# Scaling the routed rows on another engine, with the first stage and the filling of empty rows laid out anew

## What was changed

In the steps, slot 9's two scalings of `z32` leave DVE's list and enter ACT's, behind that slot's other work. In the first stage the weight loads of the first expert leave the SP queue: two are issued ahead of the table and the other six by ACT, and the work on them goes beside pieces 0 to 7; the 18 parts of `W_o` go beside pieces 8 to 25, one each; the first token products go beside the last seven pieces. The empty rows are written by 36 transfers that ACT issues, one per slot in the first three steps (counted from the step that prepares the first image), in place of 64 by SP.

```diff
+FILLS = 36
...
+        def unit_loads(eng, pc, i, e):
+
+            rows13 = w13[bass.ds(e, 1), bass.ds((2 * i + pc) * 128, 128), :]
+            eng.dma_start(r13[:, pc, 0:E], rows13.rearrange("o p e -> (o p) e")).then_inc(r13_in[pc], 16)
+            rows13 = w13[bass.ds(e, 1), bass.ds((2 * i + pc) * 128, 128), 128:E]
+            eng.dma_start(r13[:, pc, E:256], rows13.rearrange("o p e -> (o p) e")).then_inc(r13_in[pc], 16)
+            block2 = w2[bass.ds(e, 1), pc * 96:pc * 96 + 96, bass.ds(i * 128, 128)]
+            eng.dma_start(r2[:, pc, :], block2.rearrange("o p h -> (o p) h")).then_inc(r13_in[pc], 16)
...
             load_x(At(0, 0))
-            load_wte(0)
-            load_wte(1)
-            load_wte(2)
-            sp.wait_ge(pt_done, 17)
-
-            for r, lo, hi in ((raw, 0, 128), (raw2, 128, E)):
-                src = W_o[lo:hi, :].rearrange("p (h e) -> p h e", h=HEADS)
-                for col, a, b in ((0, 0, 128), (HEADS * 128, 128, E)):
-                    sp.dma_start(r[:, col:col + HEADS * (b - a)].rearrange("p (h e) -> p h e", h=HEADS), src[:, :, a:b]
-                                 ).then_inc(wo_in, 16)
-            for k in range(3, WCHUNKS):
-                v = (k - PAIRS - 3) // 2
-                if (k - PAIRS) % 2 and 0 <= v < PER_EXPERT:
-                    load_unit(v, v % 2, v // 2, 0)
+            unit_loads(sp, 0, 0, 0)
+            unit_loads(sp, 1, 0, 0)
+            for k in range(WCHUNKS):
                 load_wte(k)
+                if k == 4:
+                    sp.wait_ge(pt_done, 17)
+                    for r, lo, hi in ((raw, 0, 128), (raw2, 128, E)):
+                        src = W_o[lo:hi, :].rearrange("p (h e) -> p h e", h=HEADS)
+                        for col, a, b in ((0, 0, 128), (HEADS * 128, 128, E)):
+                            sp.dma_start(r[:, col:col + HEADS * (b - a)].rearrange("p (h e) -> p h e", h=HEADS), src[:, :, a:b]
+                                         ).then_inc(wo_in, 16)
                 if k == WCHUNKS // 2:
                     load_x(At(0, 1))
...
-            sp.wait_ge(fill_ready, 1)
-
-            def empty_slots(first, last):
-                for k in range(first, last):
-                    sp.dma_start(BUF[k * CHUNK:(k + 1) * CHUNK, :].rearrange("(p r) c -> p r c", p=R), empty[:]
-                                 ).then_inc(empty_out, 16)
-
             def step(at, nxt, main, prev, prev2):
...
-                if isinstance(at.t, int) and at.t < 2:
-
-                    third = -(-CHUNKS // 3)
-                    empty_slots((at.t + 1) * third, min((at.t + 2) * third, CHUNKS))
...
-            pe.wait_ge(wo_in, 64)
-            for q in range(PAIRS):
-                for k in range(3):
-                    n = 3 * q + k
-                    pe.wait_ge(pt_dve, n) if n >= 2 else pe.wait_ge(pt_act, 10)
-                    bank = banks[:, n % 2, 0:E]
-                    for r, lo, hi in ((raw, 0, 128), (raw2, 128, E)):
-                        part = 2 * q + k if k < 2 else HEADS + q
-                        mm = pe.transpose(bank[:, lo:hi], r[:, part * 128:part * 128 + 128], id32[0:hi - lo, 0:hi - lo])
-                    mm.then_inc(pt_done, 1)
-                wte_sum(q)
+            def wo_part(n):
+
+                if n == 0:
+                    pe.wait_ge(wo_in, 64)
+                q, k = n // 3, n % 3
+                pe.wait_ge(pt_dve, n) if n >= 2 else pe.wait_ge(pt_act, 10)
+                bank = banks[:, n % 2, 0:E]
+                for r, lo, hi in ((raw, 0, 128), (raw2, 128, E)):
+                    part = 2 * q + k if k < 2 else HEADS + q
+                    mm = pe.transpose(bank[:, lo:hi], r[:, part * 128:part * 128 + 128], id32[0:hi - lo, 0:hi - lo])
+                mm.then_inc(pt_done, 1)
...
-            for k in range(PAIRS, WCHUNKS):
-                v = (k - PAIRS) // 2
-                if (k - PAIRS) % 2 == 0 and v < PER_EXPERT:
-                    unit13(v, v % 2)
-                    unit2(v, v % 2)
-                wte_sum(k)
-            pe.wait_ge(w_in[WCHUNKS % 3], 16 * (WCHUNKS // 3 + 1))
-            pe.matmul(pSTG[0:R, 0:E], ones32[0:WREST, :], stream[0:WREST, WCHUNKS % 3, 0:E], start=False, stop=True, skip_group_check=True).then_inc(w_sum, 1)
...
-            pe.wait_ge(u2_lo, PER_EXPERT)
-            for s in TOK_SLOTS[:-4]:
-                tok(At(0, 0), s)
+            for k in range(WCHUNKS):
+                if k < PER_EXPERT:
+                    unit13(k, k % 2)
+                    unit2(k, k % 2)
+                elif k < PER_EXPERT + 3 * PAIRS:
+                    wo_part(k - PER_EXPERT)
+                wte_sum(k)
+                n = k - (WCHUNKS - len(TOK_SLOTS[:-4]))
+                if n >= 0:
+                    tok(At(0, 0), TOK_SLOTS[n])
+            pe.wait_ge(w_in[WCHUNKS % 3], 16 * (WCHUNKS // 3 + 1))
+            pe.matmul(pSTG[0:R, 0:E], ones32[0:WREST, :], stream[0:WREST, WCHUNKS % 3, 0:E], start=False, stop=True, skip_group_check=True).then_inc(w_sum, 1)
...
-            for n in range(3 * PAIRS):
-                sc.wait_ge(pt_done, 18 + n)
-                sc.activation(wo[:, 0, n, :], banks[:, n % 2, 0:E], ACT.Copy, scale=WOS).then_inc(pt_act, 1)
...
-            for n in range(9):
-                align(At(0, 0), n)
             for v in range(PER_EXPERT):
                 unit13(v, 0, v, 0)
                 unit2(v, v % 2, 0, v // 2)
+                if v + 2 < PER_EXPERT:
+                    unit_loads(sc, v % 2, v // 2 + 1, 0)
+            for n in range(9):
+                align(At(0, 0), n)
+            for n in range(3 * PAIRS):
+                sc.wait_ge(pt_done, 18 + n)
+                sc.activation(wo[:, 0, n, :], banks[:, n % 2, 0:E], ACT.Copy, scale=WOS).then_inc(pt_act, 1)
...
             sc.wait_ge(pt_dve, 1)
+            sc.wait_ge(fill_ready, 1)
+
+            def fill(first, last):
+
+                dst = BUF[first * CHUNK:last * CHUNK, :].rearrange("(k p r) c -> p k (r c)", p=R, r=5)
+                src = empty[:].rearrange("p (o r) c -> p o (r c)", o=1).to_broadcast([R, last - first, 5 * ROW])
+                sc.dma_start(dst, src).then_inc(empty_out, 16)
...
                 for s in range(HEADS):
+                    n = HEADS * (at.t + 1) + s
+                    if n < FILLS:
+                        fill(n * CHUNKS // FILLS, (n + 1) * CHUNKS // FILLS)
...
+                    if prev and s == 9:
+                        a = at.shift(-1)
+                        sc.wait_ge(xf_done, 2 * (a.t + 1))
+                        sc.wait_ge(zs_done, a.t + 1)
+                        wait(sc, zl_done, 2 * a.t)
+                        for half in (0, 1):
+                            sc.activation(z32[:, half, :], xf[:, a.par, half, :], ACT.Copy, scale=pw3[:, 6, half:half + 1]).then_inc(z32_done, 1)
...
-            wte_rows()
-            wte_rows()
-            for n in range(3 * PAIRS):
-                ve.wait_ge(pt_act, 11 + n)
-                ve.scalar_tensor_tensor(out=wo[:, 1, n, :], in0=banks[:, n % 2, 0:E], scalar=WOS, in1=wo[:, 0, n, :],
-                                        op0=ALU.mult, op1=ALU.subtract).then_inc(pt_dve, 1)
-                if n % 3 == 2:
-                    wte_rows()
...
-            for v in range(PER_EXPERT):
-                unit13(v, 0, v, 0)
-                unit2(v, v % 2, 0, v // 2)
-                for _ in range(2):
-                    wte_rows()
-            while wte_next[0] < WCHUNKS:
+            for k in range(WCHUNKS):
                 wte_rows()
+                n = k - PER_EXPERT
+                if k < PER_EXPERT:
+                    unit13(k, 0, k, 0)
+                    unit2(k, k % 2, 0, k // 2)
+                elif n < 3 * PAIRS:
+                    ve.wait_ge(pt_act, 11 + n)
+                    ve.scalar_tensor_tensor(out=wo[:, 1, n, :], in0=banks[:, n % 2, 0:E], scalar=WOS, in1=wo[:, 0, n, :],
+                                            op0=ALU.mult, op1=ALU.subtract).then_inc(pt_dve, 1)
...
-                    if prev and s == 9:
-                        ve.wait_ge(xf_done, 2 * (down.t + 1))
-                        ve.wait_ge(zs_done, down.t + 1)
-                        wait(ve, zl_done, 2 * down.t)
-                        for half in (0, 1):
-                            ve.tensor_scalar(z32[:, half, :], xf[:, down.par, half, :], pw3[:, 6, half:half + 1],
-                                             None, ALU.mult).then_inc(z32_done, 1)
```

More of the change, by code:

```diff
@@ L382, in load_unit @@
             def load_unit(v, pc, i, e):
[L384 to L392, removed]
+                wait_first(sp, u13_done, v - 1)
+                wait_first(sp, u2_done, v - 1)
+                unit_loads(sp, pc, i, e)
             sp.dma_start(small[0:EXPERTS, 0, 0:E], gate_w).then_inc(small_in, 16)
@@ L1327, in step @@
                     if isinstance(at.t, int) and at.t == 1 and s == 11:
-                        wait_first(po, empty_out, 16 * CHUNKS)
```

(1 more changed line is left out.)

## The program it belongs to

```python
h = patches(x) @ W.T + b                        # 64 images, 196 tokens, width 192
xn = layernorm(layernorm(h)) * ln_w             # attention, 12 heads
Q = xn * W_qk[head]
attn = softmax(causal(Q @ Q.T / sqrt(192)))
out = (attn @ (xn - mean(wte, axis=0))) / arange(1, 197)   # wte: 50257 x 192
h = h + concat_heads(out) @ W_o.T
xf = layernorm(h)                               # routed layer, 8 experts, top 2
buf = scatter of xf rows into 8 x 3920 slots    # a slot that gets no row stays zero
z = 2 * buf * rsqrt(mean((2 * buf)**2) + 1e-6) * norm_w[expert]
g, u = split(z @ w13[expert].T)
y = buf + (silu(g) * u) @ w2[expert].T
out = h + combine(y, top-2 weights)
```

## Baseline

| what | us |
|---|---|
| median of three runs (3576.86 to 3577.56) | 3576.87 |
| the profiled execution's own time, beside its span | 3575.49, 3573.7 |
| first sum of a table piece starts on DVE | 19.32 |
| ACT writes the first part of the table's mean (L812) | 217.55 |
| SP starts on the empty rows (L428): first issue, its length | 212.70, 0.98 |
| ACT waits for pixels of a later image until 246.92 | 5.41 |
| scaling of rows (L1056): first and last start, x128 | 303.6, 2680.2 |
| stretch 600 to 1500: busy PE, DVE, ACT, POOL | 890.16, 875.97, 801.21, 590.19 |

### Its profile

One profiled execution on the slowest core, in us unless ns is written; L12 is line 12 of the kernel. 1 busy time (PEld: TensorE's weight loads), 2 busy tenths in 40 slices (PEclk: granted clock), 3 DMA queues, 4 the chain that ended last, 5 costly groups with the idle time before them and its releaser, 6 DMA issues.

```text
span 3573.7 us, 97578 instructions
## 1 busy us (share of the span) xinstructions
PE 3356.2 (94%) x34016; PEld 2775.8 (78%) x34016; DVE 2891.3 (81%) x10984; ACT 2667.4 (75%) x8160; POOL 2185.3 (61%) x3873
## 2 busy tenths in 40 slices
PE   3479999999999999999999999999987999999998
PEld 2258888888888888888888888888875666666665
DVE  4459999999999999999999999999984455445443
ACT  1049888888898888888888888888864555555554
POOL 0015666666666666666666666666655666666667
PEclk8679999999999999999999999999998999999999
DMA  6574112112112121121121121121103344444333
GB/s 215 210 278 148 38 39 56 38 40 55 38 43 52 39 49 46 38 54 41 38 57 38 39 56 38 41 54 38 30 12 76 58 68 68 69 68 70 60 55 40
DMA packets 275936, 231.49 MB, mean 65 GB/s; under 512 B 86281, under 2 KB 261818, under 8 KB 271866
## 3 DMA queue, kind: packets, MB, share of 16 engines
q1 hardware_dynamic: 180218, 185.84, 19.3%
q0 software_dynamic: 95232, 39.41, 7.6%
HBM read 151.57 MB, written 77.97 MB: 64 GB/s over the span
## 4 chain that ended last, share of the span: by engine, by line
DVE 36%; ACT 25%; PE 24%; issue 8%; POOL 3%; DMA 2%; SPq 2%; POOLq 0%; DVEq 0%; ACTq 0%
PE banks L531 13%; ACT P L841 7%; PE banks L734 6%; DVE banks L986 6%; DVE L L1000 5%; DVE PT L1008 4%; ACT L L822 4%; ACT X L802 4%; DVE L L997 3%; ACT OT L847 3%; DVE OT L1170 2%; DVE nm L986 2%; DVE OT L1167 2%; ACT OT L849 2%; POOL out L1368 2%
## 5 line engine op out<-in xcount | busy, mean ns | idle before, releaser
L1284 POOL TENSOR_SCALAR P<-P,rinv,nreg 98x98 f32<-98x98 f32 (+1 forms) x1536 | 824.9, 545 | 635.3 <-DVE rinv L1025 629.4
L841 ACT ACTIVATE P<-banks,nm 98x98 f32<-98x98 f32 (+1 forms) x1536 | 570.7, 377 | 198.6 <-DVE nm L986 197.2
L1368 POOL DMA_INDIRECT out<-stream,desti x256 | 484.8, 1894 | 260.3 <-ACT stream L922 184.4
L595 PE MATMUL banks<-XT,L 128*98 128x98 f16 (+1 forms) x7680 | 642.6, 231 | 1.5 <-DVE L L1000 1.1
L639 PE MATMUL banks<-wo,OT 128*98 128x192 f16 x6912 | 634.0, 246 | 5.0 <-DVE OT L1170 4.8
L822 ACT ACTIVATE L<-xT,q 128x196 f16<-128x196 f32 x1536 | 618.5, 453 | 9.3
L639 PEld LDWEIGHTS banks<-wo,OT 128*98 128x98 f16 x6912 | 609.2, 125 | 20.4 <-DVE OT L1170 6.4
L531 PE MATMUL banks<-zT,w13t 128*128 128x490 f16 x2560 | 566.7, 370 | 12.7 <-DVE w2t L968 11.6
L577 PE MATMUL banks<-wtok,X 96*98 96x192 f32 x2048 | 544.5, 375 | 0.7 <-DVE hbuf L1069 0.7
L595 PEld LDWEIGHTS banks<-XT,L 128*98 128x98 f16 x7680 | 516.4, 125 | 28.4 <-DVE L L1000 2.4
L1194 DVE TENSOR_TENSOR raw<-banks,raw 128x490 f32<-128x490 f32 x256 | 171.3, 669 | 335.8 <-ACT raw L882 327.9
(11 more groups left out here) (195 smaller groups left out, 6074.0 us busy)
## 6 DMA issues: line engine op xcount, KB each, us to landing
X<-x SPq DMA_DIRECT2D x384, 189.0 KB, 4.1
stream<-L_attn_wte SPq DMA_DIRECT2D x28, 1344.0 KB, 7.9
BUF<-empty SPq DMA_DIRECT2D x64, 375.2 KB
rows<-BUF SPq DMA_DIRECT2D x64, 294.0 KB
out<-hout SPq DMA_DIRECT2D x64, 147.0 KB
r<-L_ffn_w SPq DMA_DIRECT2D x64, 96.0 KB, 2.1
rows<-BUF SPq DMA_DIRECT2D x64, 81.2 KB
BUF<-zrow,sloti POOLq DMA_INDIRECT x256, 2.6
```

The lines of the kernel that those rows point to most:

```text
L595: mm = pe.matmul(o, Lh[:, lp, s], XT[:, at.par, part, ab, 0:cols], start=(n == 0), stop=(n == 4))
L841: sc.activation(P[:, h % 4, cols], banks[0:R, h % 2, cols], ACT.Exp, bias=nm[:, h % 2, half:half + 1], scale=-1.0, accum_out=sums[:, h % 4 ...
L1284: po.tensor_scalar(P[:, h % 4, cols], P[:, h % 4, cols], rinv[:, h % 4, half:half + 1], nreg[:, half:half + 1], ALU.mult, ALU.mult).then_i ...
L1368: po.indirect_dma_start(res, bass.IndirectOffsetOnAxis(ap=desti[0:size, pc, m, :], axis=0), yout[0:size, pc, m, :], None, bounds_check=N - ...
```

## Timing with the edit

About level: a run takes 0.25% more time than it did.

The kernel took 3584.83 us (median of nine runs, 3581.16 to 3589.62) beside 3576.86 us before: a ratio of 1.0025, 95% interval 1.0015 to 1.0035, so 8 us slower. The profiled execution has a span of 3583.0 us, 9.3 us over that of before.

| in the profiled execution, us | before | after | difference |
|---|---|---|---|
| mean of the table written by ACT | 217.55 | 170.79 | -46.8 |
| from there to the first scaling of rows (step 1, slot 9) | 86.05 | 103.5 | +17.5 |
| the next 63 steps, to the last image's scaling | 2376.6 | 2415.8 | +39.2 |
| one of these steps | 37.72 | 38.35 | +0.62 |
| from there to the end | 893.5 | 892.9 | -0.6 |

The account below looks back on a forecast made before the run. DVE looked like the bound, but the chain of waits runs on ACT from slot 8 to 11, elsewhere mostly on DVE. Scaling +41, first stage -36, empty rows +6 sum to +11 us: 3588 us, range 3555 to 3622.

Parts of the forecast that it names:

- the loss on ACT: Steps, slot 9: two scalings of about 0.33 us each join ACT's gapless stretch; 64 steps x 0.65 us = 41 us lost.
- DVE's saving: Steps: the 2 x 0.42 us a step that DVE gives up is off the path and becomes idle time.
- The first stage: Before the steps: first expert's loads ahead of need bring the table's mean near 182 us from 217.5, 36 us won.
- each turn of three pieces: First stage: one turn of the ring, two sums on DVE and one on PE, takes about 15 us.
- The empty rows on ACT: First three steps: 36 issues of some 0.7 us in ACT's list lose 11 us, 6 net of the wait.
- the 5.4 us won back: Empty rows leave SP, where they made ACT wait 5.4 us for pixels; that wait goes.
- The strongest way to the other side: Steps: ACT scales in its waits for DVE's maxima, half of DVE's 0.84 us counts; near 3525 us; faster by over 0.2%: 0.28.

## Looking back

### Why the prediction was right

**The main cause.** The kernel became slower because the two scalings went into the one stretch of each step, slots 8 to 11, in which ACT sets the pace. With that part of the change alone the kernel took 3614.44 us beside 3577.94 us, a ratio of 1.0101 (1.0085 to 1.0118), and the step grew from 37.72 to 38.37 us. The new first stage, with the empty rows on ACT, won most of this back: with the scaling left on DVE it took 3549.84 us beside 3575.56 us. By these runs 36.5 us were lost and 25.7 won, 10.8 us net; the result's 8 us agrees with that within the spread of the runs (3581.16 to 3589.62 us).

**That the loss on ACT would be 41 us, 0.65 us in each step, held.** Measured: 0.62 us a step and 39 us over 63 steps in the trace, 36.5 us by the runs with the scaling moved alone. The price taken, 2 x 0.33 us by another instruction form, is close to the 0.69 us for which the pair kept ACT. The prediction had read in the chain of waits that ACT runs without a gap in this stretch. An experiment that left DVE's scaling where it was and put two more of the same form on ACT in slot 9 cost 38.8 us; the same two in slot 7, just ahead of a wait for DVE of 1.09 us, cost nothing, and the wait shrank to 0.40 us. The same pair has two prices, and the slot decides which.

**That DVE's saving would be off the path held, nearly.** DVE was busy for 875.97 of 900 us and so looked like the bound; with the scaling left out on both engines the kernel took 3542.61 us beside 3549.84 us with it on DVE, 0.15 us a step of the 0.84 us that its two records last (and of the 0.50 us by which DVE's busy time fell). After the change DVE's idle time rose from 24.0 to 50.5 us in 900, of which 23.3 us are a new wait for ACT. The Trainium skill ("Perfetto Trace Analysis", Identifying the Most-Contended Engine) says to find the most contended engine by occupancy and optimize that first. Here that engine among the three elementwise ones was DVE, and relieving it at ACT's expense lost 36.5 us; the measurement decides. At 97% and 89% busy the two engines took turns in setting the pace, so here the rule had to be asked stretch by stretch.

**The first stage was undersized, at 36 us; it gave 46.8 us.** The prediction gave the first eight table pieces, with the weight splits beside them, 53 us from 19 us on, the other twenty 100 us at 15 us for each turn of three pieces, and some 10 us to stalls, which put the mean near 182 us. It came at 170.79. DVE's sum of the eighth piece ended at 69.30 us, 50 us after the first began, and the rest took 101.5 us, in which DVE waited 10.1 us for pieces. So the stalls were as large as taken, and the term that was missized is the length of a turn: about 91 us for the twenty pieces, 13.7 us a turn (an estimate from these figures, which takes the waits of DVE as lost time). PE's wait for the first expert's weights fell from 54.9 to 2.3 us, which is more than the 46 us that the chain of before held for them. No run shows which of the first stage's rearrangements won how much.

**The empty rows on ACT were undersized by as much.** The prediction took 36 issues of 0.7 us, 11 us lost and 5.4 us of waiting for pixels won back, 6 us net; the trace shows 17.5 us lost between the mean and the first scaling of rows. The issues held ACT for 14.7 us, not far from the 11 (about 1.8 us for most of the first sixteen and 0.32 us later, in place of an even 0.7; the 0.98 us that this was taken from is a single issue, and the median of the 64 on SP was 1.21 us). The step that failed is the 5.4 us won back: ACT's waits for pixels did not go, they grew to 19.2 us, the longest 15.8. The loads of these pixels may start only when ACT has sorted the image before, and ACT, held by its issues, ended that 20.6 us after the mean, at 191.34 us; the loads then shared the DMA engines with the empty rows, and ACT went on 23.2 us later. With the rows given back to SP, the rest of the first stage kept and the scaling on DVE, the sorting ended 11.5 us after the mean, but the loads stood behind 22 transfers in SP's list; the wait was again 16.6 us, and yet ACT went on 34.7 us after the mean, in place of 43.7. That brought the kernel from 3549.84 to 3535.22 us. The transfers differ in size and order too, and no run separates this from the issuer. The Trainium skill ("DMA: Bandwidth & Descriptors", Issuing engines are not separate DMA queues) says that transfers started by different engines run on the same DMA engines and interleave, and that a second issuer saves only the time of issuing, which is usually small beside the transfer itself. The trace agrees with the first: six pixel loads that SP issued while ACT's rows were queued took 12.1 us to land (median), against 4.0 us between 600 and 1500 us. The last does not fit here: an issue lasted 1.8 us, and 750 KB at the 290 GB/s of that stretch take 2.6 us (an estimate from these two figures).

So two terms were off by about 11 us each, in opposite directions: -36 and +6 were -46.8 and +17.5, sums of -30 and -29.3. That the first stage's net gain came out right is chance.

**The strongest way to the other side** was that ACT would take up the scaling in its waits and DVE's time would count, near 3525 us (its terms give 3520: 3577 - 36 + 6 - 27). In slot 9 there was no such wait. That two extra scalings in slot 7 cost nothing shows that ACT's waits can take such work up two slots earlier.

### What to carry to other kernels

When two engines are nearly full, ask of each stretch which of them the chain of waits runs on, and move work only out of that engine's own stretch: the busy share of the whole did not tell it here. Test a move cheaply by adding a copy of the instruction in the slot in question and in one that stands ahead of a wait. And an engine that computes on the critical path should be spared a row of large transfers: here the issues themselves held it for 14 to 15 us, and the kernel with the old transfers back on SP was 14.6 us faster.

### What the runs showed of the hardware that was not expected

The empty rows, 24.6 MB, went out in 36 issues of 375 or 750 KB on ACT. Most of the first sixteen, one behind the other, lasted about 1.8 us; by 195 us they had asked for 10.8 MB and the queue had moved 7.4. By 211.9 us all of it had moved, and from there on an issue lasted 0.32 us. ACT's next instruction waited for the long ones, 10.6 us in all ahead of the pixel sorting. That the filled queue made them long is what these figures suggest; no run varied the size of the transfers or the pace of the issues alone. The scaling of 98x192 f32 from SBUF to SBUF took ACT 454 ns by its record, but a pair kept the engine for 0.69 us, as records overlap; the form from PSUM that the prediction went by lasts 333 ns.
